# Layer with gathered neighbours: one activation table set, and gathers that leave out empty slots

**Trace summary.** How to read it: one execution, slowest core, us unless ns; L and a number is a source line. 1 busy time by engine, 2 the same in 40 slices (tenths; PEclk the granted TensorE clock), 3 DMA queues, 4 the chain that set the end, 5 groups by cost and what they waited for, 6 DMA issues and landing times.

```text
span 309.1 us, 3691 instructions
## 1 busy us (share of the span) xinstructions
PE 186.0 (60%) x1110; PEld 158.4 (51%) x1110; DVE 132.5 (43%) x671; ACT 139.9 (45%) x311; POOL 94.4 (31%) x115
## 2 busy tenths in 40 slices
PE   1739699640185879298878528650583285957640
PEld 1527587530174767197767426450473184946520
DVE  1229557010097780716874201240185063567430
ACT  1012143400124282739999772210245274688884
POOL 3457102777300036000000007776047315610000
PEclk9999685995556678879999968776599559597965
DMA  8999200433200004110011123333013204311112
GB/s 222 325 311 347 88 0 19 103 107 106 77 0 0 3 25 104 42 34 3 33 35 37 34 68 90 108 104 104 4 35 104 69 33 136 89 49 34 36 36 71
DMA packets 20982, 24.92 MB, mean 81 GB/s; under 512 B 2016, under 2 KB 17888, under 8 KB 20960
## 3 DMA queue, kind: packets, MB, share of 16 engines
q0 software_dynamic: 4608, 12.59, 15.0%
q1 hardware_dynamic: 16352, 12.06, 13.0%
HBM read 20.45 MB, written 4.19 MB: 80 GB/s over the span
## 4 chain that ended last, share of the span: by engine, by line
PE 33%; ACT 23%; issue 19%; another core or an unknown queue 16%; DVE 8%; ACTq 0%; DVEq 0%
PE PS L944 8%; PE PS L1056 7%; ACT L451 5%; PE PS L1044 3%; PE PS L1046 3%; PE PS L1009 3%; ACT first_row L424 3%; ACT exps L416 2%; PE PS L935 2%; ACT weight L435 2%; ACT L454 2%; ACT y_sb L443 2%; DVE X L775 1%; PE PS L918 1%
## 5 line engine op out<-in xcount | busy, mean ns | idle before, releaser
L1056 PE MATMUL PS<-WvT,y_sb 128*128 128x256 f32 x128 | 41.4, 456 | 33.0 <-ACT y_sb L443 32.3
L314 POOL DMA_INDIRECT xd<-x_rows,d_row x32 | 30.6, 957 | 98.6 <-DMA x_rows<-X 62.7
L1044 PE MATMUL PS<-ident,both_rows 128*128 128x128 f32 x128 | 32.6, 346 | 25.1 <-DVE both_rows L755 11.7
L944 PE MATMUL PS<-M,xt 128*128 128x256 f32 x128 | 39.5, 463 | 11.7 <-ACT xt L371 8.6
L1056 PEld LDWEIGHTS PS<-WvT,y_sb 128*128 128x128 f32 x128 | 26.0, 222 | 39.8 <-ACT y_sb L443 35.4
L775 DVE SCALAR_TENSOR_TENSOR X<-PS,inv,X 128x256 f32<-128x256 f32 x32 | 15.4, 483 | 66.9 <-PE PS L1056 62.2
L1044 PEld LDWEIGHTS PS<-ident,both_rows 128*128 128x128 f32 x128 | 26.2, 250 | 26.9 <-issue 19.5
L944 PEld LDWEIGHTS PS<-M,xt 128*128 128x128 f32 x128 | 28.4, 233 | 18.3 <-ACT xt L371 9.9
L314 POOL DMA_INDIRECT xd<-in_x,d_row x32 | 30.5, 955 | 18.5 <-DVE d_row L581 9.4
L709 DVE CUSTOM_DVE_ANT_0 prod<-Q,xd,d_none 128x256 f32<-128x256 f32 x64 | 28.4, 481 | 8.4 <-DMA xd<-x_rows,d_row 8.4
L318 POOL DMA_INDIRECT xo<-in_x,e_row x16 | 15.2, 952 | 54.5 <-DVE e_row L671 50.3
(11 more groups left out here) (125 smaller groups left out, 303.9 us busy)
## 6 DMA issues: line engine op xcount, KB each, us to landing
adj_words<-in_adj SPq DMA_DIRECT2D x4, 1024.0 KB, 7.1
X<-in_x SPq DMA_DIRECT2D x2, 1024.0 KB
x_rows<-X SPq DMA_DIRECT2D x7, 256.0 KB, 2.1
out<-X SPq DMA_DIRECT2D x7, 256.0 KB
W<-in_L_gnn_Wq SPq DMA_DIRECT2D x2, 256.0 KB
W<-in_L_gnn_Wk SPq DMA_DIRECT2D x2, 256.0 KB
xd<-in_x,d_row POOLq DMA_INDIRECT x32
W<-in_L_gnn_Wv SPq DMA_DIRECT2D x2, 256.0 KB
```

The lines of the kernel that those rows point to most:

```text
L314: pool.indirect_dma_start(xd[:, t, k, :], None, rows, bass.IndirectOffsetOnAxis(ap=d_row[:, t, k:k + 1], axis=0)).then_inc(d_in[t], 16)
L944: last = nc.tensor.matmul(PS[:, 7, j * D:j * D + D], xt[:, z % 2, j, h, :], M[:, z // PAIRS, h, :], start=(h == 0), stop=(h == H - 1))
L1044: nc.tensor.matmul(PS[:, 4, at_h:at_h + P], both_rows[:, n % 2, j, h * P:h * P + P], ident[:, :], start=True, stop=False)
L1056: last = nc.tensor.matmul(projected_into(j), y_sb[:, n % 2, j, h, :], WvT[:, layer, h, :], start=(h == 0), stop=(h == H - 1))
```

**Starting point.**

- median of three runs: 311.3 us
- the profiled execution's own time; its span: 310.94 us; 309.1 us
- PE, DVE, ScalarE, POOL busy: 186.0 (60%), 132.5 (43%), 139.9 (45%), 94.4 us (31%)
- chain that ended last: PE 33%, ScalarE 23%, issue 19%, another core or an unknown queue 16%, DVE 8%
- gathers over the whole execution: 12.59 MB, 15.0% of the 16 DMA engines
- mean granted TensorE clock: 0.797 of full speed
- POOL's own set-up ends; DVE's; DVE's next operation: 3.63; 2.87; 8.79 us

**Reference program.**

```python
q = x @ Wq.T; k = x @ Wk.T; v = x @ Wv.T          # x: 2048 x 256
mask = adj.T                                      # true with chance 1/1024: about 2 neighbours a row
scores = where(mask, q @ k.T, -1e30)
attn = where(mask, softmax(scores, axis=1), 0)
x = layernorm(x + attn @ v)                       # twice, with weights of their own
```

**Change tried.** The first ScalarE instruction is now a load of the set that holds both logarithm and exponential. Slots without a neighbour get 4096 (PAST) as their row number, larger than the last row, 2047, and every gather has a bounds check that leaves such rows out without an error. A slot left out keeps what its buffer held, so xd and xo are filled with zeros at the start, half each by POOL and DVE, and POOL waits for all four fills ahead of its first gather. DVE works out the large number in one more operation per list, d_past and e_past.

```diff
+PAST = float(2 * N)
...
+        d_past = sb("d_past", [P, QT, S])
+        e_past = sb("e_past", [P, HT])
...
@@ GpSimd, after its constants
+            pool.memset(xd[:, HT:T, :, :], 0.0).then_inc(s["cleared"], 1)
+            pool.memset(xo[:, 0:HT, :], 0.0).then_inc(s["cleared"], 1)
+            pool.wait_ge(s["cleared"], 4)
+
             def direct(rows, t):
                 for k in range(S):
                     pool.indirect_dma_start(xd[:, t, k, :], None, rows,
-                                            bass.IndirectOffsetOnAxis(ap=d_row[:, t, k:k + 1], axis=0)).then_inc(d_in[t], 16)
+                                            bass.IndirectOffsetOnAxis(ap=d_row[:, t, k:k + 1], axis=0),
+                                            bounds_check=N - 1, oob_is_err=False).then_inc(d_in[t], 16)
             def overflow(rows, t):
                 pool.indirect_dma_start(xo[:, t, :], None, rows,
-                                        bass.IndirectOffsetOnAxis(ap=e_row[:, t:t + 1], axis=0)).then_inc(o_in[t], 16)
+                                        bass.IndirectOffsetOnAxis(ap=e_row[:, t:t + 1], axis=0),
+                                        bounds_check=N - 1, oob_is_err=False).then_inc(o_in[t], 16)
@@ ScalarE, its first instruction
+            act.preload_act_table_set("natural_log_exp_and_others")
@@ VectorE, after the constants of its own
+            dve.memset(xd[:, 0:HT, :, :], 0.0).then_inc(s["cleared"], 1)
+            dve.memset(xo[:, HT:T, :], 0.0).then_inc(s["cleared"], 1)
@@ direct_rows
+                chain(dve.tensor_scalar(d_past[:, :, :], top[:, tiles, 0:S], float(NW), PAST, ALU.is_lt, ALU.mult))
...
-                dve.tensor_scalar(d_row[:, tiles, :], d_code[:, :, :], float(CODE0), 0.0, ALU.subtract,
-                                  ALU.max).then_inc(s["directs"], 1)
+                dve.scalar_tensor_tensor(out=d_row[:, tiles, :], in0=d_code[:, :, :], scalar=-float(CODE0), in1=d_past[:, :, :],
+                                         op0=ALU.add, op1=ALU.max).then_inc(s["directs"], 1)
@@ what_edges_get
-                dve.tensor_scalar(e_row[:, tiles], code_e[:, :], float(CODE0), 0.0, ALU.subtract,
-                                  ALU.max).then_inc(s["listed"], 1)
+                chain(dve.tensor_scalar(e_past[:, :], code_e[:, :], 0.0, PAST, ALU.is_equal, ALU.mult))
+                chained()
+                dve.scalar_tensor_tensor(out=e_row[:, tiles], in0=code_e[:, :], scalar=-float(CODE0), in1=e_past[:, :],
+                                         op0=ALU.add, op1=ALU.max).then_inc(s["listed"], 1)
```

More of the change, by code:

```diff
@@ L172, in edges_and_dense @@
             dist_ready own_ready own_t_ps own_t_sb l_ps listed over_ready flag m_ps m_sb xt_ps xt_sb q_ps q_sb
-            qe_ready s_done sk_in sk_ready masked topped me_ready ds_ready totalled first_in both_in p_ready a_ready
+            qe_ready s_done sk_in sk_ready cleared masked topped me_ready ds_ready totalled first_in both_in p_ready a_ready
             y_ready y_sb_ready o_ready res stats spread logged rooted scaled normed normed_last x1_stored stored""".split()
```

**Forecast.** ScalarE with its table loads was taken to bound part of layer 0, POOL's runs of gathers three long stops. 310.94 - 19.3 (table loads) + 0.4 (index arithmetic), with gathers and fills at 0, gave 292 us; range 268 to 306.

**Effect.** Change in run time: -9.4%.

The changed kernel takes **282.2 us** (median of 4 runs, 277.7 to 290.8) where the kernel before takes 309.6 (4 runs, 307.4 to 314.4): a ratio of 0.906, 95% interval 0.891 to 0.922. The forecast was 292. A second set of runs gave 282.4 and 0.894 (0.882 to 0.906). The profiled execution took 281.74 us, its span is 279.9.

A forecast was written before the change was run, and what follows sets the result against it.

The forecast's parts named there:

- One table set, 19.3 us: Both layers: removing ScalarE's 32 table loads of 1.28 us each takes 19.3 us off the kernel.
- The forecast of layer 0 (13.4): Layer 0: 0.65 at pair 2, 2.57 at pair 3, 3.6 in pairs 4 to 6, 6.6 at its end.
- Layer 1's 5.9: Layer 1: loads removed give 0.92 us ahead of PE in pair 5 and 5.0 at the end.
- The loads lie beside gathers or PE work that is late anyway; nothing: Layer 1, pairs 0 to 4: removing the table loads there gains nothing.
- Index beyond the last row, "I take 0": All gathers: POOL's time per gather stays the same, 0 us, within bounds of -0.32 and +0.95 us.
- a gather of another length: Sign that the forecast is wrong: gathers not lasting the 0.95 us they took before.
- each 0.1 us is 6 us: 60 gathers lie ahead of three long stops, so each 0.1 us per gather changes the kernel by 6 us.
- only when POOL is through: In three stretches VectorE or ScalarE stops until within some 4 us of the end of POOL's run of gathers.
- dearer gathers: Rival: the check adds POOL time per gather; at 0.5 us more the kernel takes 322 us; chance 0.16.
- gathers get cheaper: Rival: left-out descriptors save POOL up to 0.32 us per gather, stops end earlier, 273 us; chance 0.22.
- Filling with zeros, 0: Start of the kernel: POOL's and DVE's fills are hidden by later idle time, 0 us; otherwise 4 us.
- The stops move: Engines' long waits during gathers may lengthen or shorten by some 8 us; spread 284 to 300, no separate case.

The follow-up runs named there:

- the wide fill: Kernel before with only the one table set, plus a POOL fill of 320 words behind each of the 96 gathers: 241.0 us, ratio 0.785.
- the table set alone: Kernel before with only the line that preloads the one table set: 297.3 us, repeated 293.3 us (ratio 0.923).
- The run of fills without the check: Changed kernel with no bounds check on the gathers and empty slots reading row 0; table set, fills and index arithmetic kept: 295.7 us.

**Why the prediction came out as it did.**

- **One table set, 19.3 us: right.** Measured by itself it gave 22 and 25 us below the kernel before beside it (16 and 22 fastest against fastest). The forecast of layer 0 (13.4) shows as the first gather of layer 1 13.6 us earlier. That the two agree to 0.2 us is partly luck: this gather, or the fill in its place, came at 185.15, 190.37 and 193.45 in the three traces with the loads, and between 167.75 and 179.73 in the ten without them and without the wide fill, so that other pairs of traces would have shown 5 to 26 us. The single terms can be followed in the profile after: 3.28 at pair 3 (2.57 forecast), 0.91 + 0.91 + 1.53 = 3.35 in pairs 4 to 6 (3.6), 2.50 ahead of layer 0's last projection (2.46), 2.41 ahead of layer 1's (2.4). Layer 1's 5.9 is met by two traces of the table set alone (117.7 and 117.8 us against 123.95 before) and missed by the two others without the check (120.6 and 124.7): the stops scatter more than the term. "The loads lie beside gathers or PE work that is late anyway; nothing" fits those two traces; without gathers the loads of layer 1 are worth up to 10.0.

  The Trainium skill's 2.66 us for a switch (ScalarE: Activation LUTs, What ACT_TABLE_LOAD costs) isn't borne out: by it these exposed terms would be twice as large, an estimate of some 40 us, and 18 to 25 were measured in the four kernels that have the table set and no check.

- **Index beyond the last row, "I take 0": the size nearly right, the price wrong.** A gather became 0.06 us longer, inside the bounds. By the prediction's own signs "a gather of another length" meant wrong. The failed step is "each 0.1 us is 6 us": by it the check would cost 3.6 us. The runs show the opposite sign beside the table set, 10 to 15 us gained by the check alone (medians). The price came from reading as engines that go on "only when POOL is through". They go on when PE's late signal comes. For the first stop of layer 1 that is shortly after the run of gathers, but in the profile after, 225.74 lies in the middle of a run, and so did 68.36 before. The runs with spaced gathers refute the price outright: 0.24 us more from gather to gather should have cost 60 x 0.24 = 14 us and gave 43 to 52.

  The same step failed in the rivals: dearer gathers are not slower here, and "gathers get cheaper" did not happen, since the gather goes by its indices as the earlier trace rows suggested and leaving a third of the rows out gave nothing.

  The Trainium skill's 12 cycles an element for branching on data (GPSIMD Engine Reference, Elementwise — side-by-side cycle accounting) make an estimate of 1.28 us a gather. That isn't what a check costs here: 0.06.

- **Filling with zeros, 0: right as far as these runs tell.** The fills took 5.2 and 5.3 us, ended at 8.8 (POOL) and 9.2 (DVE), and moved the first gather from 10.86 to 11.94. The run of fills without the check took 295.7, the table set alone 297.3 and 293.3.

- **Index arithmetic, +0.4: not told apart.** The overflow gathers of layer 0 moved from 51.44 to 52.41, no more than the first gather did.

- **"The stops move", some 8 us as the spread and not a case:** this is where the missing 10 us lie. The kernel's runs spread by some 3% because of them, and the case that would have mattered most, that they need not be there, was not among the rivals. That 282 lies inside the range of 268 to 306 is owed to the table set; the 10 us beyond the forecast come from an effect that the sum doesn't have, and fell into the range by luck. "No instruction of this core" was a wrong reading of "remote".

**What stays open.** Shown: in layer 1 without gathers no signal of PE is late; with gathers 1.25 us apart some 60 to 83 us of late signals stand in every whole trace; at 1.49 apart 7. That the check acts beside the table set, 22 runs with both (median 282.5) against 22 with the table set and no check (296.4) show; without the table set no gain shows. How it acts is only argued: its 0.05 us of distance would fit, and its layer 1 has less of late signals, but over the span they add up to some 61 to 74 us, hardly fewer than without it, and plain gathers 1.30 us apart were not run. Why gathers in close order hold back PE's signals isn't known. It is no backlog of the gathers: in the traces at 1.25, 1.30 and 1.49 us the first packet of a gather moves some 1.7 us after its start and the last 0.6 to 1.2 us after that, for the 24th as for the first.

**What to carry to other kernels.**

Where an engine stops for long with "remote" as releaser on a single core, look for the signal of the core's own PE: compare the end of the matmuls that should raise it with the start of the waiting instruction. If gathers run back to back at that time, try putting something between them before tuning anything else; here 0.24 us per gather took 15 to 18% off the table set alone. And don't price a unit of POOL's time by the end of a run of gathers until an experiment has changed that time.

**What the chip showed that was not expected.**

Slower gathers made the kernel with the table set faster, twice: the check (+0.06 us a gather) by 10 to 15 us, the fill (+0.24 from start to start) by 43 to 52. The granted clock goes the same way. By stretch, the row of layer 1 (length, then the busy times and counts of PE, weight loads, DVE, ScalarE and POOL, the clock, the DMA share, GB/s) reads, before:

```profile
185.00:309.00 124.00, 67.54 (x320) 58.01 (x318) 48.67 (x218) 59.16 (x132) 45.76 (x48) 0.75 0.24 69
```

after:

```profile
171.50:279.90 108.40, 63.08 (x318) 54.42 (x316) 48.16 (x218) 37.73 (x116) 48.70 (x48) 0.78 0.20 59
```

and with the wide fill:

```profile
144.60:235.70 91.10, 61.48 (x320) 53.18 (x318) 48.90 (x218) 38.12 (x116) 64.72 (x96) 0.86 0.33 93
```

The same 320 matmuls kept PE busy for 67.5 us at a mean clock of 0.75 and for 61.5 at 0.86, so 6 of the 33 us between the first row and the last are PE's own work at a higher clock; the rest is time in which PE was idle.
